# Patch weights ahead of the text weights, ScalarE's powers, a convolution read from PSUM and residual biases ahead of the scan

## The diff under test

In the patch stage all five patch weights are requested before any text weight; `tok_mult` is loaded for 72 partitions, not 128. The low halves of layer 0's attention weights move from GpSimd to VectorE, behind the folding; the halves of its feed-forward weights move from the patch stage into the text encoder, and layer 1's feed-forward weights are requested later. In the SSM the inverse roots and roots move from GpSimd (power) to ScalarE (logarithm, exponential), the image rows' normalisation and the skip product from VectorE to ScalarE. The convolution reads u from PSUM and adds into `uc` in place, without a padded copy. The value projection of pair 0's second tile and all of pair 1's come later; the residual biases are added before the scan units and not between them. Steps of the back stand earlier between the units, `back_x` among them. The fillers before the last pair's output projection (6), its transposes (28) and the experts' second product (7) become 2, 18 and 2, and the Gelu table is loaded before the last copies.

```diff
-    def first_attn_low(self, pool):
-        pool.wait_ge(self.attn_high_done, 1)
-        w, raw, gpsimd = self.qkv[:, 0], self.qkv_raw, self.nc.gpsimd
-        gpsimd.tensor_scalar(raw[:, 0:3:2], raw[:, 0:3:2], W_SCALE, None, ALU.mult).then_inc(self.attn_scaled, 1)
-        pool.wait_ge(self.attn_scaled, 1)
-        gpsimd.tensor_tensor(w[:, 1], raw[:, 0], w[:, 0], ALU.subtract)
-        gpsimd.tensor_tensor(w[:, 3], raw[:, 2], self.qkv_high3[:], ALU.subtract).then_inc(self.attn_low_done, 1)
+    def first_attn_high(self, act):
+        act.wait_ge(self.attn_loaded, 16 * self.N_ATTN)
+        w, scalar = self.qkv[:, 0], self.nc.scalar
+        scalar.mul(w[:, 0], self.qkv_raw[:, 0], W_SCALE).then_inc(self.attn_scaled, 1)
+        scalar.mul(self.qkv_high3[:], self.qkv_raw[:, 2], self.low_scale[:, 0:1]).then_inc(self.attn_scaled, 1)
+        scalar.mul(w[:, 2], self.qkv_raw[:, 1], W_SCALE).then_inc(self.attn_high_done, 1)
+
+    def first_attn_low(self, dve, part):
+        dve.wait_ge(self.attn_scaled, part + 1)
+        w, raw, vector = self.qkv[:, 0], self.qkv_raw, self.nc.vector
+        if part == 0:
+            vector.scalar_tensor_tensor(w[:, 1], raw[:, 0], W_SCALE, w[:, 0], ALU.mult, ALU.subtract)
+        else:
+            vector.scalar_tensor_tensor(w[:, 3], raw[:, 2], W_SCALE, self.qkv_high3[:], ALU.mult, ALU.subtract).then_inc(self.attn_low_done, 1)
...
                 load_attn(1)
-                load_ffn(1)
                 sp.wait_ge(s_const, 3)
                 ssm_weights.load(sp, 0)
                 ssm_weights.load(sp, 1)
                 small.load_late(sp)
+                load_ffn(1)
...
+                    if l == 0:
+                        weights.ffn_high(act, 0, 0)
                     probabilities(g, 0)
                     probabilities(g, 2)
-                    if l:
-                        weights.ffn_high(act, l, 1)
+                    weights.ffn_high(act, l, 1)
...
-                for part in range(3):
-                    weights.ffn_low(dve, 0, part)
                 low_k(1)
...
-                        if u == 0 and l:
+                        if u == 0:
                             weights.ffn_low(dve, l, 0)
-                        if u == 1 and l:
+                        if u == 1:
                             weights.ffn_low(dve, l, 2)
...
+        mult = sb("tok_mult", [R, WF])
...
                 for shift in range(5):
                     sp.dma_start(w5[:, shift], io["tok_w5"][:, shift]).then_inc(s_w5[shift], 16)
-                    if shift == 1:
-                        sp.wait_ge(s_zero, 1)
-                        weights.load_attn(sp, 0)
+                sp.wait_ge(s_zero, 1)
+                weights.load_attn(sp, 0)
+                weights.load_attn_rows(sp, 0)
                 weights.load_ffn(sp, 0)
-                weights.load_attn_rows(sp, 0)
                 weights.load_ffn_rows(sp, 0)
...
+                weights.first_attn_low(dve, 0)
+                weights.first_attn_low(dve, 1)
...
                 act.wait_ge(s_zero, 1)
-                weights.attn_high(act, 0)
-                weights.ffn_high(act, 0, 0)
-                weights.ffn_high(act, 0, 1)
+                weights.first_attn_high(act)
...
                 nc.gpsimd.tensor_tensor(emb_rstd[:], emb_var[:], half[:].to_broadcast([P, B]), ALU.pow).then_inc(s_rstd_e, 1)
-                weights.first_attn_low(pool)
...
-                            last.then_inc(done, 1)
+                        nc.tensor.matmul(bank[:, 0:W2T], w1[:, at], x1, start=False, stop=True).then_inc(done, 1)
...
-                        back = {4: (back_op, 0), 5: (back_op, 1), 13: (back_T,), 15: (back_logits,), 17: (back_token_logits,), 22: (back_T3,)}
-                        front = {6: (front_dt, 0), 7: (front_dt, 1)}
+                        back = {3: (back_op, 0), 4: (back_op, 1), 10: (back_T,), 13: (back_logits,), 15: (back_token_logits,), 20: (back_T3,),
+                                22: (back_x,)}
+                        front = {2: (front_dt, 1, 0), 4: (front_dt, 1, 1), 10: (front_v, 1, 0), 14: (front_v, 1, 1)}
                         for n in range(UNITS):
                             m = UNITS * j + n
                             if n in back and not first:
                                 back[n][0](j - 1, *back[n][1:])
-                            if n in front and not last_pair:
-                                front[n][0](j + 1, *front[n][1:])
+                            if n in front and first:
+                                front[n][0](*front[n][1:])
...
                             if m >= 2:
                                 pe.wait_ge(s_cs, m - 1)
                             else:
-                                pe.wait_ge(F["up"], NPAIR)
+                                pe.wait_ge(F["conv"], NPAIR)
                             projected(pb[2 + n % 2], wC, j, n, s_C)
-                        if not first:
-                            back_x(j - 1)
...
                     front_T(1)
-                    for tile in range(2):
-                        front_v(0, tile)
+                    front_v(0, 0)
                     for tile in range(2):
                         front_u(1, tile)
                     for tile in range(2):
                         front_dt(0, tile)
-                    for tile in range(2):
-                        front_v(1, tile)
+                    front_v(0, 1)
                     for j in range(NPAIR):
                         scan_steps(j, j == 0, j == NPAIR - 1)
-                    keep_busy(pb[7], 6)
+                    keep_busy(pb[7], 2)
                     for seg in range(2):
                         back_op(NPAIR - 1, seg)
-                    for piece, n in ((back_T, 28), (back_logits, 3), (back_token_logits, 2), (back_T3, 14), (back_x, 2)):
+                    for piece, n in ((back_T, 18), (back_logits, 3), (back_token_logits, 2), (back_T3, 14), (back_x, 2)):
                         keep_busy(pb[0], n)
...
+                    def front_rs(j):
+                        act.wait_ge(F["var"], j + 1)
+                        nc.scalar.activation(ln_f[:], ve_f[:], ACT.Ln).then_inc(F["rs"], 1)
+                        act.wait_ge(F["rs"], 2 * j + 1)
+                        nc.scalar.activation(rs_f[:], ln_f[:], ACT.Exp, scale=-0.5).then_inc(F["rs"], 1)
+
+                    def image_rows(j, z_i, scale, bias, done):
+                        for i in range(2):
+                            last = nc.scalar.activation(z_i[:, i, :], H_img[:, 2 * j + i, :], ACT.Identity,
+                                                        scale=scale[0:N_IMG, 2 + i:3 + i], bias=bias[0:N_IMG, i:i + 1])
+                        last.then_inc(done, 1)
+
+                    def front_xn(j):
+                        act.wait_ge(s_agg, 2 * j + 2)
+                        act.wait_ge(F["T"], j)
+                        image_rows(j, xn_i, rs_f, nb_f, F["xn"])
+
+                    def front_skip(j):
+                        act.wait_ge(F["conv"], j + 1)
                         for seg in range(2):
-                            last = nc.scalar.copy(u_pad[:, seg, :, KC - 1:], pb[U_BANK[j] + seg][:, 0:W2T].rearrange("p (s t) -> p s t", s=2))
-                        last.then_inc(F["up"], 1)
+                            last = nc.scalar.mul(y[:, j, seg].rearrange("p (s t) -> p s t", s=2), uc[:, j, seg], wconv[:, seg, KC + 1:KC + 2])
+                        last.then_inc(F["y0"], 1)
+
+                    def back_pw(j):
+                        act.wait_ge(K["var"], j + 1)
+                        nc.scalar.activation(sm[:, 2:4, :], sm[:, 0:2, :], ACT.Ln).then_inc(K["pw"], 1)
+                        act.wait_ge(K["pw"], 2 * j + 1)
+                        nc.scalar.activation(sm[:, 4:6, :], sm[:, 2:4, :], ACT.Exp, scale=0.5).then_inc(K["pw"], 1)
+
+                    def back_zn(j):
+                        act.wait_ge(bd, BD * j + 4)
+                        act.wait_ge(K["x"], j)
+                        image_rows(j, zn_i, sm[:, 7, :], nb_b, K["zn"])
 
...
-                        back = {14: back_zT, 16: back_logits_copy, 20: back_exp, 23: back_ct}
-                        front = {2: front_uc1, 8: front_softplus, 10: front_sigmoid}
+                        back = {7: back_pw, 10: back_zn, 12: back_zT, 14: back_logits_copy, 18: back_exp, 21: back_ct, 23: back_xt}
+                        front = {1: (front_high, 1), 3: (front_exp_v, 0), 6: (front_softplus, 1), 9: (front_skip, 1), 11: (front_sigmoid, 0),
+                                 16: (front_exp_v, 1), 18: (front_sigmoid, 1)}
...
-                            if n in front and not last_pair:
-                                front[n](j + 1)
-                            if n == 1 and first:
-                                front_sigmoid(0)
-                        if not first:
-                            back_xt(j - 1)
+                            if n in front and first:
```

(135 more changed lines are left out.)

34 lines of the change are left out of this document (13 added, 21 removed).

## The program it belongs to

```python
h = _L0_tok_ref(x, gamma, beta, W, b)         # patches of 5 shifted images, layer norm, product: 36 rows
h = concatenate([h, _L0_txt_ref(...)], axis=1)  # text encoder: 4 layers, 12 heads, width 192, 128 rows
h = h + _L0_attn_ref(_layernorm(h), ...)      # the SSM
h = h + _L0_ffn_ref(_layernorm(h), ...)       # soft mixture of 8 experts with 4 slots each

# the SSM, x: [B, 164, 192], d_state = 16, K = 4
uv = x @ Wi + bi
u, v = uv[..., :dm], uv[..., dm:]
u_conv = bconv + sum(u_pad[:, k:k + L, :] * Wconv[:, k] for k in range(K))
dt = softplus(u_conv @ Wdt + bdt)
Bt = (u_conv @ WB + bB).reshape(B, L, dm, ds)
Ct = (u_conv @ WC + bC).reshape(B, L, dm, ds)
A = -exp(A_log)
def step(s, (dt_t, u_t, B_tt, C_tt)):
    s = s * exp(dt_e * A) + dt_e * B_tt * u_t[..., None]
    return s, sum(C_tt * s, axis=-1) + D * u_t
y = scan(step) * sigmoid(v)
return y @ Wo + bo
```

## Baseline

| | us |
|---|---|
| median of 3 runs (lowest, highest) | 476.05 (475.24, 480.24) |
| profiled execution: its time | 474.93 |
| its span on the slowest core | 473.1 |
| spans of all cores | 465.5 to 473.1 |

### Its profile

The page is one execution under the profiler, slowest core; times in us unless marked ns, Lnnn a source line. Parts: engine busy times, 40 slices in busy tenths (PEclk is TensorE's granted clock), DMA queues, the critical chain, the costliest instruction groups (busy, mean ns, idle before and its releaser), DMA issues. The chain is left out here.

```text
span 473.1 us, 10567 instructions; the slowest of 8 cores (465.5 to 473.1 us)
## 1 busy us (share of the span) xinstructions
PE 371.3 (78%) x4065; PEld 271.3 (57%) x4065; DVE 352.9 (75%) x836; ACT 214.8 (45%) x454; POOL 184.8 (39%) x201
## 2 busy tenths in 40 slices
PE   0277856987889787997789987598968796978987
PEld 0177644867768576775776767365534453545443
DVE  3489656677788889788896878879999979673422
ACT  1301212775758658596676666147523221330021
POOL 3308012462145612454215452302688655543100
PEclk9997978897999989999998999989999998886997
DMA  7888245904150472407150030000000000000001
GB/s 135 175 206 223 60 113 144 247 25 109 43 98 3 138 187 55 85 3 193 29 127 14 3 86 2 2 0 0 1 1 1 0 1 1 1 1 0 1 1 43
DMA packets 18434, 30.27 MB, mean 64 GB/s; under 512 B 3300, under 2 KB 12107, under 8 KB 18384
## 3 DMA queue, kind: packets, MB, share of 16 engines
q1 hardware_dynamic: 18192, 29.20, 25.6%
q0 software_dynamic: 192, 0.39, 0.4%
HBM read 28.97 MB, written 0.50 MB: 62 GB/s over the span
## 5 line engine op out<-in xcount | busy, mean ns | idle before, releaser
L1902 POOL TENSOR_TENSOR y<-y,cstate 128x328 f32<-128x328 f32 x48 | 58.6, 1220 | 53.7 <-DVE cstate L1839 53.2
L908 POOL TENSOR_TENSOR shift<-key_bias,neg_max 128x384 bf16<-128x384 bf16 x64 | 52.3, 847 | 68.6 <-DVE neg_max L736 68.6
L1632 ACT ACTIVATE decay<-dt,a_neg 128x326 f32<-128x326 f32 x48 | 27.0, 566 | 64.6 <-DVE state L1831 64.2
L1412 PE MATMUL bank<-u,wC 128*128 128x328 f16 (+1 forms) x240 | 43.2, 312 | 15.2 <-DVE cstate L1839 15.1
L1831 DVE TENSOR_TENSOR_SCAN state<-decay,inp 128x328 f32<-128x328 f32 x48 | 44.2, 920 | 0.3
L1412 PE MATMUL bank<-u,wB 128*128 128x328 f16 (+1 forms) x240 | 43.6, 314 | 0.5 <-DVE inp L1819 0.5
L1412 PEld LDWEIGHTS bank<-u,wC 128*128 128x128 f16 (+1 forms) x240 | 21.4, 100 | 33.7 <-DVE cstate L1839 25.2
L736 DVE TENSOR_REDUCE neg_max<-txt_scores 128x6 f32<-128x768 f32 x32 | 29.1, 949 | 8.9 <-PE txt_scores L389 8.9
L590 ACT ACTIVATE probsT<-txt_scores 128x768 f32<-128x768 f32 x32 | 25.9, 810 | 18.2 <-PE txt_scores L406 16.9
L1200 PE MATMUL tok_bank<-tok_w,tok_b 108*128 108x192 f32 x90 | 21.3, 415 | 13.8 <-DMA tok_w<-in_tok_w 13.8
L1412 PEld LDWEIGHTS bank<-u,wB 128*128 128x128 f16 (+1 forms) x240 | 23.6, 100 | 13.6 <-issue 1.7
(11 more groups left out here) (288 smaller groups left out, 934.1 us busy)
## 6 DMA issues: line engine op xcount, KB each, us to landing
tok_w<-in_tok_w SPq DMA_DIRECT2D x5, 729.0 KB
w_qkv_raw<-in_wqkv SPq DMA_DIRECT2D x12, 240.0 KB
w_raw<-in_w SPq DMA_DIRECT2D x12, 192.0 KB
w_raw<-in_w SPq DMA_DIRECT2D x4, 576.0 KB
stage<-in_wB SPq DMA_DIRECT2D x12, 192.0 KB
stage<-in_wC SPq DMA_DIRECT2D x12, 192.0 KB
w_qkv_raw<-in_wqkv SPq DMA_DIRECT2D x4, 480.0 KB
w_raw<-in_w SPq DMA_DIRECT2D x4, 384.0 KB
```

What stands on the lines that cost most here:

```text
L908: nc.gpsimd.tensor_tensor(shift[:, r], key_bias[:, g % B:g % B + 1, :].to_broadcast([P, 3, S]), neg_max[:, r].unsqueeze(2).to_broadcast([P ...
L1412: last = nc.tensor.matmul(bank[:, 0:W2T], w[0:r, a, n * P:(n + 1) * P], u16[0:r, j, b, :], start=(k == 0), stop=(k == len(PASSES) - 1))
L1632: nc.scalar.activation(decay[:, n % 2, :, 1:], dt[:, j, segment(n)].rearrange("p (s t) -> p s t", s=2)[:, :, 1:], ACT.Exp, scale=a_neg[:, ...
L1902: nc.gpsimd.tensor_tensor(total, total, cstate[:, n % 2, :], ALU.add).then_inc(s_acc, 1)
```

## Measured

New time over old: 0.966, so faster.

The kernel takes 462.38 us (median of 4 runs, 458.96 to 466.02) against 477.04 us before (median of 4): a ratio of 0.966, 95% interval 0.955 to 0.977. That is 14.7 us less, faster as predicted and within 1 us of the predicted 461.5 us, but the parts of the sum came out otherwise.

The account below looks back on a forecast made before the run. No single engine bounds the kernel; each place touched ends with another wait. Gains 6 + 6 + 5 = 17 us, less 1.5 for work pushed onto GpSimd and 1 for slower clocks: about -14.5, 461.5 us, range 454 to 469.

Parts of the forecast that it names:

- items for the scan: Scan: bias additions about 4 us, skip product 0.7, powers and image rows 1.5, convolution from PSUM 1.5; 6 in the sum.
- The patch stage: Patch stage: folding without GpSimd's part, patch weights requested first; text encoder begins 5 to 5.5 us earlier, TensorE ends the stage.
- The text encoder: Feed-forward halves moved behind the first scores: 1 us more gain, since most of it is paid later in the layer.
- The residual biases: Scan: GpSimd's bias additions between units cost about 4 us; moved ahead, they cost VectorE perhaps 1 to 2 us.
- the skip product, the powers and the image rows: Scan: skip product leaving VectorE gives 0.7 us, powers and image rows of the first pair about 1.5 us.
- The convolution read from PSUM: Convolution ahead of the scan: reading PSUM drops a copy and starts on the first tile, gaining 1.5 us.
- The second pair and the clock: A unit inside the scan gives back 1 us of the earlier output products; slower clocks take 1 us from the sum.
- The tail: Behind the output products' start: powers and split normalisation give 2.3 us, fewer fillers before the expert products 1 us.
- ScalarE's powers and the split normalisation: Tail: powers on ScalarE, two of about 1 us on GpSimd before, and the split normalisation give 2.3 us.
- The prediction's rival: Fewer fillers halve TensorE's clock in the tail, value products stall the scan; ends near 482 us; chance of slower 0.03.
- the term of 1 us: Tail: fewer fillers before the expert products give 1 us.
- The hand-over: Output products, held back by preceding products and fillers until 436.32 us, can begin some 2.5 us earlier.

## Review

### Why the total was right and its parts were not

**The main cause.** Two pieces make the gain, each worth about 13 us by itself. One is the patch stage: with the patch weights requested first and the low halves of the text weights on VectorE, the text encoder begins 8.7 us earlier (60.1 to 51.4 us, median of the cores), and put alone on the old kernel this saved 13.4 us. The other is the SSM's scan and what follows it: the first pair's 24 units take 4.7 us less, and the output projection starts 5.6 us sooner behind the last scan; with the patch stage put back, the rest saved 12.5 us.

**Why the two do not add.** Together they save 17.2 us. The 95% intervals are 11 to 17 us for the patch part, 10 to 14 for the rest and 11 to 21 for both, so the kernels' times alone say only that the sum of 26 is not reached. The median core of the profiles gained 9.7 us by the patch part, 10.5 by the rest and 15.6 by both, 4.6 less than the sum. Of these 2.1 lie behind the start of the second pair, where TensorE's clock falls to 1.2 GHz at other places in each kernel: from the second pair's first scan to the end the median core took 101.5 us before, 100.0 with the patch part alone, 97.0 with the rest alone and 97.7 with both. In that stretch the changed kernel's own cores took 97.2 to 97.7 us where 25 to 29 us of it were at half clock, and 101.1 to 101.3 where 36 were. The rest of the gap is spread over the earlier stages and not separated from the cores' scatter.

**Luck.** The total came out because errors cancelled: the patch stage and the hand-over gave 6 to 7 us more than forecast, the second pair took 3 to 4 us more and the front and the tail gave nothing. The prediction's own sum is loose too. Its items for the scan (4, 0.7, 1.5 and 1.5) add up to 7.7 us and enter the sum as 6.

**The patch stage, expected 5 to 5.5 us, measured 8.7.** The mechanism was half of the matter. The prediction put the loss on VectorE folding the patch weights beside GpSimd. VectorE's operations did fall from 0.59 to 0.35 us each. But with only the old order of requests put back they stayed at 0.34 us and the stage still ended 6.3 us later, since each group of nine waited for its weights. With only GpSimd's preparation put back the folding stayed at 0.35 us too, and the stage ended 8.4 us later: GpSimd's operations took 9 us, started behind the late text weights, and held the inverse roots queued behind them. So against the kernel before either half alone gives 2.4 or 0.2 us and both give 8.7; against the kernel with both put back (59.0 us) it is 1.3, nothing, and 7.6. The mis-sized term is TensorE's, which the prediction expected to end the stage 5 to 5.5 us earlier, with no row for it. What TensorE waited for was the last patch weights. On core 4 they came at 34.7 us instead of 45.5, and the 18 products on them took 3.19 us in both kernels.

**The text encoder, expected 1 us less, measured 0.4 us more.** That is nothing beside the cores' 236.5 to 241.0 us before: no gain from moving the feed-forward halves shows. No run separated it.

**The residual biases, expected 4 us in the scan less 1 to 2 us ahead of it, measured 3.3 and 0.** With only the biases put back between the units, the first pair took 3.3 us more, and its 24 scans 3.2 us more in sum: two took 2.04 us instead of 0.83, three more 1.00 to 1.22. The section "SBUF: two separate sides" of the Trainium skill's page "SBUF — State Buffer" says that VectorE operations with two SBUF inputs and GpSimd take a shared pair of ports in turn, each holding it for a whole instruction. The trace agrees: scans with two SBUF inputs grew to 2.04 us, and products with one input in PSUM stayed at 0.47 and 0.48 us. The other 1.4 us of the first pair's 4.7 were not separated. The prediction had put 2.2 us on the skip product, the powers and the image rows. Ahead of the scan the additions cost nothing that can be seen: the front took 22.7 us with and without them.

**The convolution read from PSUM, expected 1.5 us, measured 0.** The copy is gone and the first convolution starts about 1 us earlier in its stage, but it takes longer. For pair 0, core 5 before and core 1 after, each up to the convolution's last operation:

```profile
311.57 0.79 DVE L1705 TENSOR_SCALAR conv<-u_pad,wconv 128x328 f32<-128x328 f32 x2
...
312.29 1.95 DVE L1708 SCALAR_TENSOR_TENSOR conv<-u_pad,wconv,conv 128x328 f32<-128x328 f32 x4
...
314.18 1.01 DVE L1708 SCALAR_TENSOR_TENSOR uc<-u_pad,wconv,conv 128x328 f32<-128x328 f32 x2
```

```profile
300.08 0.62 DVE L1734 TENSOR_SCALAR uc<-bank,wconv 128x328 f32<-128x328 f32 x1
300.73 0.56 DVE L1737 SCALAR_TENSOR_TENSOR uc<-bank,wconv,uc 128x326 f32<-128x326 f32 x1
301.20 0.61 DVE L1734 TENSOR_SCALAR uc<-bank,wconv 128x328 f32<-128x328 f32 x1
301.73 2.52 DVE L1737 SCALAR_TENSOR_TENSOR uc<-bank,wconv,uc 128x324 f32<-128x324 f32 x5
```

From SBUF the eight take 3.6 us (311.57 to 315.19), from PSUM 4.2 (300.08 to 304.25), and the second convolution grows alike: on these cores it starts 16.2 us into the stage instead of 16.8 and ends at 20.4 in both. The two `tensor_scalar` operations are longer, 0.61 us each against 0.44 from SBUF; the six `scalar_tensor_tensor` take 0.55 us each from either. The rest lies between operations, where the new order adds in place (0.65 us from the first start to the second, against 0.36 before). That was not in the sum. No run separated this from the other edits of the front, so it is read from the two traces alone.

**The second pair and the clock, expected -1.5 us and a unit of +1, measured +2.5.** The prediction set aside 1 us for slower clocks in the whole kernel and put the risk in the tail. The largest single piece was in the scan: TensorE stands idle for 2.2 us, waiting for the softmaxes ahead of unit 20, and its granted clock then fell on every core (on core 1 from 1.00 to 0.52 over the next 7 us), so that a projection of 5 products took 1.57 us instead of 0.87 while VectorE waited for it. Six products that nobody reads, put into that wait, removed this fall on all eight cores and brought the kernel from 459.8 to 454.2 us (against 477.0 and 477.6 us for the kernel before beside them). They did not remove every fall: on five cores the next came 7 us later, on three in the output products. With both parts of the patch stage put back, the same wait in the same code was followed by no such fall, and the pair took 55.3 us on six cores. On these the clock fell in the output products, which took 6.6 to 6.8 us; on the other two it fell for 3.4 us from 2.3 us behind the transposes on. So filling the idle time removes the fall, but the idle time doesn't decide it alone; what else does, these runs leave open. The section "Part 1: The HAM clock gate" of the Trainium skill's page "TensorE: Matmul & The Clock Gate" says that the throttled state is the default and activity releases it. The trace with the filler agrees as far as the filled wait goes (granted clock 1.00 over the next 7 us); the page's sentence doesn't tell the two kernels with the same wait apart.

**The tail, expected 3.3 us behind the output products' start, measured 0.1 in the median and a loss of 3 on three cores.** ScalarE's powers and the split normalisation gave 2.1 us of the 2.3 forecast (7.3 us from the first residual addition to the transposes before, 5.2 after). But the output products took 5.4 or 6.8 us on six cores, and the experts 12.0 to 12.1 or 14.2 to 14.6 us depending on the core. Restoring the removed fillers brought them to 3.9 us and to 12.3 to 12.5 us on all eight cores. The whole tail then took 36.2 us everywhere, 0.5 us more than the changed kernel's best cores and 3.6 less than its three slowest. The prediction's rival, that fewer fillers let the clock fall in the tail, was thus real: the term of 1 us that it counted as a gain for fewer fillers was a loss of up to 3.6 us on a core, though not the 20 that the rival needed. What this is worth to the kernel's time is not shown, since the fillers were put back in one run only, and which of the three places matters isn't either.

**The hand-over, expected 2.5 us, measured 5.6.** Between the last scan and the output projection TensorE's queue held `back_x` (the former pair's slot inputs, 3.6 us on core 0), with a wait of 1.9 us ahead of it for the copy of the transposed weights, and six fillers (2.7 us at half clock, now two in 0.6). The second pair now pays `back_x` inside, 2.3 us of TensorE between units 21 and 22. The prediction named these pieces and mis-sized them.

### What to carry to other kernels

When a transfer order and an engine assignment change together, each can be worth nothing alone: here 0.2 and 2.4 us, together 8.7. Before counting a saved stage as saved time, look at TensorE's waits behind it: one fall of its clock behind an idle time of 2.2 us put 4 us into the second pair. Compare the whole stretch to the end, too, for where that fall stayed away, another came later and took 2.8 of them back. Products without a reader were free in such a wait, and removing them from a tail wants the clock's rows of every core beside it, not of one. An operation moved to read PSUM directly should be priced from rows with that source, not from the copy it saves.

### What the runs showed of the hardware that was not expected

- The same instructions behind the patch stage took 55.3 or 59.2 us in the second pair; on core 1 of the changed kernel and of the one with the patch stage put back the units up to 18 kept step within 0.2 us, and the rest of the difference came behind, with the granted clock. Both times occurred in one execution as well: with the tail's fillers restored, two cores took 55.3 us and six 59.2.
- The whole stretch from the second pair's first scan to the end, with the same instructions, took about 97.2 us on a core with 25 us of it at half clock and 101.2 with 36. With the tail's fillers restored it took 93.6 us with 12 and 97.7 with 22.
- `tensor_scalar` over 128x328 fp32 took 0.61 us from PSUM and 0.44 from SBUF; `scalar_tensor_tensor` 0.55 from either.
- GpSimd's `tensor_scalar` over 128x1920 fp32 took 5.05 us, with no VectorE work beside it as with it. VectorE paid: 11 foldings that began beside GpSimd's preparation took 10.44 us, 0.95 each, and 0.35 each without it.
